# A node table with rows of 64 floats: x beside the layer-0 sum, plain scatters, and readers that add the two halves

## The edit

The table `halves1` has two rows of 32 floats for each node: `x` in the even one, and in the odd one zero or the layer-0 sum. Read as `nodes1`, it has rows of 64 floats. It is built in 26 tiles of up to 32 nodes a partition: `x` is loaded into every other 32 floats of an SBUF tile whose rest GpSimd has zeroed, and the tile is stored. The sums are scattered plainly into odd rows; a row that ends no run gets an index out of bounds and is skipped. The carry is still added. The gathers of layer 1 fetch 64 floats, and VectorE reduces the pairs to 32; the passage into the output does the same in 26 tiles, three a chunk, where it had 20 tiles of 80 partitions in the first five chunks. The first rows are put to the output behind chunk 9 of the gathers, where it was chunk 6.

```diff
@@ -54,14 +54,14 @@
 K_112R = 3 / 8
 K_112I = -1 / 8
 
-FILL_P = 80
-FILL_ROWS = 125
-COPY_PARTS = 5
-FILLS = NODES // FILL_P // FILL_ROWS
-FILL_CHUNKS = 5
+SPAN = NODES // P
+TILE_ROWS = 32
+TILES = [(j, min(TILE_ROWS, SPAN - j)) for j in range(0, SPAN, TILE_ROWS)] + [(SPAN, 1)]
+FILL_TILES = 3
+FILL_CHUNKS = -(-len(TILES) // FILL_TILES)
+PUT_LAG = 9
 TURN_SLOTS = 1
 EARLY_SLOTS = 19
-PUT_LAG = 6
 WIDE = HEADS * FEAT
 SEEDED = GROUP + 1
...
@@ -156,7 +156,8 @@
             return ctx.enter_context(nc.semaphore(name))
 
 
-        nodes1 = nc.dram_tensor("nodes1", [NODES + SLOTS, FEAT], F32).ap()
+        halves1 = nc.dram_tensor("halves1", [2 * NODES + SLOTS, FEAT], F32).ap()
+        nodes1 = halves1.rearrange("(n two) f -> n (two f)", two=2)
         key_pad = nc.dram_tensor("key_pad", [P * SORT_COLS + 1], F32).ap()
         pay_dram = nc.dram_tensor("pay_dram", [P * SORT_COLS], F32).ap()
...
@@ -238,7 +239,7 @@
         f1e = carve([2, GROUP, MUL * 5]).rearrange("p b t (v o) -> p b t v o", o=5)
         crs = carve([3, GROUP, MUL * 3]).rearrange("p b t (v o) -> p b t v o", o=3)
         carve = carver(arena0)
-        lring = carve([2, 2 * GROUP, FEAT])
+        lring = carve([2, 2 * GROUP, 2 * FEAT])
         hT = carve([2, 2 * P])
         wT = carve([2, 4 * P])
         weighted = carve([WIDE, SEEDED])
@@ -257,6 +258,7 @@
         carve = carver(arena1)
         lxc = carve([2 * GROUP, FEAT])
         lsq = carve([2 * GROUP, FEAT])
+        joined_rows = carve([2 * GROUP, FEAT])
         lh = carve([2, 2 * GROUP, FEAT])
         weight_sum = carve([WIDE, SEEDED])
 
@@ -266,7 +268,8 @@
         vsq = prods[:, 0:3 * COLS].rearrange("p (c o) -> p c o", o=3)
         vn = prods[:, 3 * COLS:6 * COLS].rearrange("p (k c) -> p k c", k=3)
         record = prods[:, 0:RECORD * COLS].rearrange("p (c k) -> p c k", k=RECORD)
-        fill = prods[0:FILL_P, 0:2 * FILL_ROWS * FEAT].rearrange("p (b n) -> p b n", b=2)
+        filled = prods[:, 0:2 * TILE_ROWS * FEAT].rearrange("p (b r f) -> p b r f", b=2, f=FEAT)
+        paired = sb("paired", [P, 2, TILE_ROWS, 2, FEAT])
 
         mean = sb("mean", [P, 2, 2 * GROUP])
         lsum = sb("lsum", [P, 2, 2 * GROUP])
...
@@ -404,6 +410,16 @@
         def windows(a, start, n):
 
             return bass.AP(tensor=a.tensor, offset=start, ap=[[COLS, n], [1, COLS + 2]])
+
+        def node_rows(a, m):
+            j, n = TILES[m]
+            if j == SPAN:
+                return a[P * SPAN:NODES].rearrange("(p r) f -> p r f", r=1)
+            return a[0:P * SPAN].rearrange("(p r) f -> p r f", r=SPAN)[:, j:j + n]
+
+        def tile_rows(a, m):
+            j, n = TILES[m]
+            return a[0:NODES - P * SPAN if j == SPAN else P, m % 2, 0:n]
 
         def chunk_cols(n):
             return bass.ds(n * GROUP, GROUP)
@@ -509,45 +525,49 @@
                 sp.dma_start(distb[:, n % 2], dist_row[chunk_cols(n)].rearrange("c p -> (c p)")
                              .partition_broadcast(HIDDEN)).then_inc(dist_bc[n % 2], DMA)
 
-            def copy_nodes(part):
-                sp.wait_ge(x_in[0], GATHERED * (part + 1))
-                some = bass.ds(part * NODES // COPY_PARTS, NODES // COPY_PARTS)
-                sp.dma_start(nodes1[some].rearrange("(a b) d -> a (b d)", a=200),
-                             x[some].rearrange("(a b) d -> a (b d)", a=200)).then_inc(copied, DMA)
-
+            def pair_load(m):
+                if m >= 2:
+                    sp.wait_ge(tile_out[m % 2], DMA * (m // 2))
+                sp.dma_start(tile_rows(paired[:, :, :, 0], m), node_rows(x, m)).then_inc(tile_in[m % 2], DMA)
+
+            def pair_store(m):
+                sp.wait_ge(tile_in[m % 2], DMA * (m // 2 + 1))
+                sp.dma_start(node_rows(nodes1, m), tile_rows(paired, m).rearrange("p r two f -> p r (two f)")
+                             ).then_inc(tile_out[m % 2], DMA)
+
+            sp.dma_start(halves1[2 * NODES:2 * NODES + SLOTS].rearrange("(a b) d -> a (b d)", a=784),
+                         x[0:SLOTS].rearrange("(a b) d -> a (b d)", a=784)).then_inc(dumps_in, DMA)
+            sp.wait_ge(zeroed, 1)
+            pair_load(0)
             for n in range(CHUNKS):
                 dist_load(n)
-                if 2 <= n < 2 + COPY_PARTS:
-                    copy_nodes(n - 2)
-            sp.dma_start(nodes1[NODES:NODES + SLOTS].rearrange("(a b) d -> a (b d)", a=784),
-                         x[0:SLOTS].rearrange("(a b) d -> a (b d)", a=784)).then_inc(copied, DMA)
+                for m in range(len(TILES)):
+                    if m // 4 + 2 == n:
+                        if m + 1 < len(TILES):
+                            pair_load(m + 1)
+                        pair_store(m)
 
             sp.wait_ge(sorting, SORT_STEPS)
             sorted_pairs(sorted_out, srcorder_in, key_ext[:], pay[:])
 
-            rows_in = nodes1[0:NODES].rearrange("(p r) d -> p (r d)", p=FILL_P)
-            rows_to = out.rearrange("(p r) d -> p (r d)", p=FILL_P)
-            width = FILL_ROWS * FEAT
-
-            def fill_load(m, b):
-                sp.dma_start(fill[:, b], rows_in[:, bass.ds(m * width, width)]).then_inc(fill_in[b], DMA)
-
-            def fill_store(m, b):
+            def fill_load(m):
+                if m >= 2:
+                    sp.wait_ge(fill_joined, m - 1)
+                sp.dma_start(tile_rows(paired, m).rearrange("p r two f -> p r (two f)"), node_rows(nodes1, m)
+                             ).then_inc(fill_in[m % 2], DMA)
+
+            def fill_store(m):
                 sp.wait_ge(fill_added, m + 1)
-                sp.dma_start(rows_to[:, bass.ds(m * width, width)], fill[:, b]).then_inc(fill_out[b], DMA)
+                sp.dma_start(node_rows(out, m), tile_rows(filled, m)).then_inc(fill_out[m % 2], DMA)
 
             sp.wait_ge(carry_out[0], DMA)
-            fill_load(0, 0)
-            fill_load(1, 1)
-            with sp.Fori(0, FILLS // 2 - 1) as i:
-                for b in range(2):
-                    fill_store(2 * i + b, b)
-                    sp.wait_ge(fill_out[b], DMA * (i + 1))
-                    fill_load(2 * i + 2 + b, b)
+            fill_load(0)
+            for m in range(len(TILES)):
+                if m + 1 < len(TILES):
+                    fill_load(m + 1)
+                fill_store(m)
             for b in range(2):
-                fill_store(FILLS - 2 + b, b)
-            for b in range(2):
-                sp.wait_ge(fill_out[b], DMA * FILLS // 2)
+                sp.wait_ge(fill_out[b], DMA * len(TILES) // 2)
                 sp.wait_ge(state_out[b], DMA * CHUNKS // 2)
             sp.wait_ge(put_out, GATHERED * CHUNKS)
             sp.wait_ge(carry_out[1], DMA)
@@ -569,6 +589,8 @@
             pool.memset(hidden[HIDDEN:HIDDEN + 1], 1.0).then_inc(prefilled, 1)
             pool.wait_ge(prefilled, 7)
             bound = pool.to_reg(NODES - 1)
+            half_bound = pool.to_reg(2 * NODES - 1)
+            pool.memset(paired[:, :, :, 1], 0.0).then_inc(zeroed, 1)
 
 
             pool.wait_ge(flagged, 1)
@@ -608,20 +630,23 @@
                                             ).then_inc(x_in[n % 2], DMA)
 
 
-            pool.wait_ge(copied, (COPY_PARTS + 1) * DMA)
+            for b in range(2):
+                pool.wait_ge(tile_out[b], DMA * len(TILES) // 2)
+            pool.wait_ge(dumps_in, DMA)
             for n in range(CHUNKS):
                 pool.wait_ge(rows_ready, n + 1)
                 if n >= 2:
                     pool.wait_ge(rows_out[n % 2], GATHERED * (n // 2))
                 for c in range(n * GROUP, (n + 1) * GROUP):
-                    pool.indirect_dma_start(nodes1, bass.IndirectOffsetOnAxis(ap=idx_dst[:, c:c + 1], axis=0),
-                                            rows[:, c], None, compute_op=ALU.add).then_inc(rows_out[n % 2], DMA)
+                    pool.indirect_dma_start(halves1, bass.IndirectOffsetOnAxis(ap=idx_dst[:, c:c + 1], axis=0),
+                                            rows[:, c], None, bounds_check=half_bound, oob_is_err=False
+                                            ).then_inc(rows_out[n % 2], DMA)
 
 
             for b in range(2):
                 pool.wait_ge(rows_out[b], GATHERED * CHUNKS // 2)
             pool.wait_ge(carried, 1)
-            pool.indirect_dma_start(nodes1, bass.IndirectOffsetOnAxis(ap=idx_carry[:, 0:1], axis=0), carry[:],
+            pool.indirect_dma_start(halves1, bass.IndirectOffsetOnAxis(ap=idx_carry[:, 0:1], axis=0), carry[:],
                                     None, compute_op=ALU.add).then_inc(carry_out[0], DMA)
 
 
@@ -629,8 +654,7 @@
 
             def gather_l(n, b):
                 if n >= 2:
-                    pool.wait_ge(l_centered, n - 1)
-                    pool.wait_ge(l_based, n - 1)
+                    pool.wait_ge(l_joined, n - 1)
                 for k, idx in enumerate((idx_src, idx_dst_s)):
                     for t in range(GROUP):
                         c = n * GROUP + t
@@ -650,12 +674,12 @@
```

(74 more changed lines are left out.)

## The program it belongs to

```python
    edge_index = jnp.stack([src, dst])
    h = jnp.maximum(_layernorm(x, axis=-1), 0.0)
    x = x + _L0_gnn_ref(h, edge_weight, edge_attr_3, edge_index, L0_gnn_w1, L0_gnn_b1, L0_gnn_w2, L0_gnn_b2)
    h = jnp.maximum(_layernorm(x, axis=-1), 0.0)
    x = x + _L1_gnn_ref(h, edge_index, L1_gnn_w, L1_gnn_fc_w, L1_gnn_fc_b, L1_gnn_bias)
    return x
# of _L0_gnn_ref: msg is made from h[src] and the edge's data
        out = jnp.zeros((features.shape[0], msg.shape[1]), dtype=features.dtype)
        out = out.at[dst].add(msg)
# of _L1_gnn_ref: softmax over the edges of one src
        msg = att[:, :, None] * hp[:, dst, :]
        agg = jax.vmap(lambda m: jax.ops.segment_sum(m, src, num_segments=n))(msg)
        out = agg.mean(axis=0) + bias
```

## Baseline

| | |
|---|---|
| median of 3 runs | 1422.26 us (1421.07 to 1423.88) |
| the profiled execution's own time | 1421.32 us |
| its span in the trace | 1419.5 us |
| GpSimd (POOL) busy | 1087.7 us, 77% of the span |
| VectorE (DVE) busy | 752.6 us, 53% |
| TensorE matmuls (PE) busy | 531.3 us, 37% |
| ScalarE (ACT) busy | 342.1 us, 24% |
| moved by DMA | 79.80 MB, mean 56 GB/s |

### Its profile

How to read it: one execution, slowest core, us unless ns; L and a number is a source line. 1 busy time by engine, 2 the same in 40 slices (tenths; PEclk the granted TensorE clock), 3 DMA queues, 4 the chain that set the end, 5 groups by cost and what they waited for, 6 DMA issues and landing times.

```text
span 1419.5 us, 10031 instructions
## 1 busy us (share of the span) xinstructions
PE 531.3 (37%) x2732; PEld 449.8 (32%) x2732; DVE 752.6 (53%) x1626; ACT 342.1 (24%) x1247; POOL 1087.7 (77%) x996
## 2 busy tenths in 40 slices
PE   1599999999011000000043434441331331331200
PEld 0388888888010000000033333331331331321200
DVE  6789999998888810000277776545135135135000
ACT  3645454551333300000022222212112112112000
POOL 6777777778888888887777777777777777777775
PEclk9999999999555555555555555555555555555555
DMA  3333341322222222224166663110110110110100
GB/s 89 106 88 91 98 124 39 101 35 9 9 9 9 16 15 9 9 9 66 36 185 187 180 192 104 41 40 12 41 40 12 41 40 13 41 40 12 39 12 10
DMA packets 62416, 79.80 MB, mean 56 GB/s; under 512 B 43572, under 2 KB 57541, under 8 KB 60372
## 3 DMA queue, kind: packets, MB, share of 16 engines
q1 hardware_dynamic: 6788, 49.61, 12.1%
q0 software_dynamic: 53552, 15.87, 11.5%
q10 hardware_dynamic: 2016, 13.65, 2.4%
HBM read 46.16 MB, written 49.28 MB: 67 GB/s over the span
## 4 chain that ended last, share of the span: by engine, by line
POOL 41%; issue 13%; DMA 0%; POOLq 0%
POOL arena L637 26%; POOL out_dram L645 13%; POOL nodes L617 1%; DMA nodes<-carry,idx_carry 0%; POOLq L151 0%; POOL end_state L666 0%; POOL out_dram L670 0%; POOL end_row L653 0%; POOLq L633 0%; POOLq L642 0%; POOLq L665 0%; POOLq L649 0%
## 5 line engine op out<-in xcount | busy, mean ns | idle before, releaser
L617 POOL DMA_INDIRECT nodes<-rows,idx_dst x196 | 309.8, 1580 | 68.4 <-issue 59.5
L606 POOL DMA_INDIRECT rows<-in_x_dram,idx_src x196 | 207.2, 1057 | 68.0 <-issue 61.1
L645 POOL DMA_INDIRECT out_dram<-rows,idx_out x196 | 191.0, 974 | 59.7 <-issue 59.7
L637 POOL DMA_INDIRECT arena<-nodes,idx_src x196 | 185.7, 947 | 63.5 <-issue 61.7
L637 POOL DMA_INDIRECT arena<-nodes,idx_dst_s x196 | 185.0, 944 | 59.7 <-issue 59.7
L1380 DVE TENSOR_REDUCE lsum<-arena 128x28 f32<-128x896 f32 x14 | 15.2, 1084 | 377.0 <-DMA arena<-nodes,idx_dst_s 377.0
L881 PE MATMUL psM<-w2p,arena 65*128 65x384 f32 x392 | 170.7, 523 | 34.0 <-DVE prods L1209 17.5
L944 PE MATMUL psR<-ident,arena 128*128 128x128 f32 x56 | 19.0, 442 | 388.7 <-DVE arena L1396 388.7
L892 PEld LDWEIGHTS psR<-prods,ident 128*128 128x128 f32 x896 | 125.1, 197 | 38.3 <-issue 2.6
L944 PEld LDWEIGHTS psR<-ident,arena 128*128 128x128 f32 x56 | 10.7, 251 | 390.7 <-issue 208.6
L892 PE MATMUL psR<-prods,ident 128*128 128x112 f32 x896 | 123.8, 278 | 0.5 <-DVE prods L1215 0.5
(11 more groups left out here) (216 smaller groups left out, 1273.7 us busy)
## 6 DMA issues: line engine op xcount, KB each, us to landing
states<-hd ACTq DMA_DIRECT2D x14, 952.0 KB, 3.9
nodes<-in_x_dram SPq DMA_DIRECT2D x5, 2500.0 KB, 10.3
prods<-nodes SPq DMA_DIRECT2D x10, 1250.0 KB, 7.8
out_dram<-prods SPq DMA_DIRECT2D x10, 1250.0 KB, 7.7
arena<-dist_row SPq DMA_DIRECT2D x14, 448.0 KB, 4.7
rows<-in_x_dram,idx_src POOLq DMA_INDIRECT x196
nodes<-in_x_dram SPq DMA_DIRECT2D x1, 3136.0 KB, 13.8
nodes<-rows,idx_dst POOLq DMA_INDIRECT x196, 3.0
```

The lines of the kernel that those rows point to most:

```text
L606: pool.indirect_dma_start(x_src[:, c], None, x, bass.IndirectOffsetOnAxis(ap=idx_src[:, c:c + 1], axis=0)).then_inc(x_in[n % 2], DMA)
L617: pool.indirect_dma_start(nodes1, bass.IndirectOffsetOnAxis(ap=idx_dst[:, c:c + 1], axis=0), rows[:, c], None, compute_op=ALU.add).then_in ...
L637: pool.indirect_dma_start(lring[:, b, k * GROUP + t], None, nodes1, bass.IndirectOffsetOnAxis(ap=idx[:, c:c + 1], axis=0)).then_inc(l_in[b ...
L645: pool.indirect_dma_start(out, bass.IndirectOffsetOnAxis(ap=idx_out[:, c:c + 1], axis=0), rows[:, c], None, bounds_check=bound, oob_is_err ...
```

## A guess before measuring

GpSimd, issuing every indirect DMA one after another, was taken to bound the kernel where the change acts. Plain scatters would save 110 to 127 us, all on the path: 1422 - 117 = 1305 us, range 1288 to 1345.

## Measured

The edit saved 7.9% of the run time.

| | before | changed |
|---|---|---|
| median | 1423.07 us of 4 runs (1421.07 to 1424.02) | 1309.70 us of 4 runs (1308.30 to 1313.35) |
| span in the trace | 1419.5 us | 1311.5 us |
| ratio | | 0.9209, 95% interval 0.9187 to 0.9231 |
| GpSimd busy | 1087.7 us | 986.0 us |
| VectorE busy | 752.6 us | 823.9 us |

The page of the changed kernel, parts 2 to 6. The three L641, L628 and L669 rows answer to those of the earlier trace rows: scatters, gathers of `x`, writes to the output.

What follows compares the result with a forecast made beforehand.

Steps and rivals of the forecast that it cites:

- GpSimd's issue bounds the stage: Layer 0 to the layer-1 gathers: GpSimd issues every indirect DMA in turn; 196 scatter-adds cost 378.2 us, all on the path.
- The price of a plain scatter: Layer-0 scatters: 1.28 to 1.37 us each, so 251 to 268 us for 196, 110 to 127 us less.
- The vanished wait: Before layer 0's scatters: idle time counted in their 378.2 us, 117 us taken off; x gathers end near 281 us.
- The table is built in time: Before the first scatter: 26 tiles at 6 to 8.5 us, 155 to 220 us in all, done before about 281 us.
- The feared way to end slower: Tile loads in 128-byte pieces cost double, 14 us a tile or more; about 1435 us; chance of slower 0.04.
- The sort stays out of the way: Sorted indices at about 498.5 us, delayed 10 to 30; scatters end near 545, leaving some 40 us of slack.
- Gathers of 256 bytes a row cost GpSimd nothing: Layer-1 gathers: fetching 256 bytes a row was expected to add no GpSimd time.
- VectorE's work stays off the path: VectorE joins the halves off the path, no size given; the rest of its layer-1 work stays about the same.

## Looking back

### Why the prediction was right, and which of its terms were off

The prediction said 1305 us, 1288 to 1345; the changed kernel takes 1309.7, for 1423.1 before. The main cause is the addition in the scatters: with it each of the 196 scatters keeps GpSimd 1.54 us busy in the median, without it 0.96 to 0.97. The kernel before with only the addition taken out took 1310.8 us; the changed kernel with only the addition put back took 1416.7.

- **GpSimd's issue bounds the stage: right, and shown by more than the row it was read from.** The forecast read this from the chain of waits and counted each scatter as its busy time and the 0.3 us of idle time before it. That chain goes back only to 638.8 us and covers 54% of the span, with 1% of it in the scatters, so it does not reach most of the stage. The runs do: in six kernels (before, changed, and four variants of them) the stretch from the first layer-1 gather to the end lay between 752.4 and 755.6 us, so what is saved ahead of it arrives at the end nearly unchanged.
- **The price of a plain scatter: right.** It was taken from neighbours of the same engine and shape, the writes to the output at 1.28 us and the gathers of `x` at 1.37, which gave 251 to 268 us for the 196, or 110 to 127 less. Measured: 203.2 busy and 61.1 idle, 264.3 us, 113.9 less. The upper neighbour was the closer one.
- **The vanished wait: sized wrong.** The forecast took 117 us off the path: the whole difference of the scatters with the idle time before them, and so with the 8.9 us that the first of them waited for the copy of `x`. It left the end of the x gathers at 281 us. They ended 7.6 us later than before: they started 3.0 us later and took 4.6 us longer, so the first scatter started only 1.1 us earlier, and 2.5 to 3.0 us earlier in three variants of the changed kernel (scatters that add again, spare rows in place of skipped ones, half of the scatters). In the profiled executions 113.9 us of the scatters less 7.6, and 1.6 us saved behind them, are the 108 us between the spans, within the rounding. The medians differ by 113.4 us, only 3.6 less than forecast, as the profiled execution of the changed kernel was the slowest of four; so the time came out nearer to the forecast than this term did. Of the 4.6 us not all need be the change's: in the kernel before with plain scatters, whose code up to there is the same, the x gathers took 2.4 us longer than before too (270.7 for 268.3). What lengthens them is not settled.
- **The table is built in time: right.** Forecast 6 to 8.5 us a tile and 155 to 220 us in all; the first load is issued at 19.0 us, the last store at 222.1 and lands within about 7, so 210 us, 8.1 a tile. The first scatter starts at 288.5 us and waits for none of it. The feared way to end slower was that loads in 128-byte pieces cost double. In the changed kernel 0.93 of the DMA engines' time moved 239 GB/s with a third of the table's bytes in such pieces (60 to 200 us); in the kernel before 0.66 moved 185 GB/s with long rows (720 to 850 us). Scaled to a full share, an estimate, that is 257 against 280 GB/s, 8% less and far from double. Other transfers ran beside both, so the 8% need not be the pieces' alone. The Trainium skill, page DMA: Bandwidth & Descriptors, in its opening table, puts the least transfer for full rate at 512 bytes; the trace agrees in direction.
- **The sort stays out of the way: right, with its times off.** The forecast had the sorted indices at 498.5 us in the kernel before, 10 to 30 us later in the changed one, and the scatters done near 545. 498.5 us is when the sorted pairs had been loaded; the last indices made of them were written at 504.8. In the changed kernel the pairs arrived 7.6 us later than before, less than forecast, the last indices were ready at 512.4 us and the scatters ended at 552.5, so 40 us of slack were left, and 45 to the first layer-1 gather. With half of the scatters left out, GpSimd waited 87.8 us for these indices and the gathers started at 513.8 us: the time fell to 1268.0 us in one run, where GpSimd's order alone would have given about 1178, an estimate from 98 scatters at 1.35 us.
- **Gathers of 256 bytes a row cost GpSimd nothing: right.** 185.8 and 185.4 us busy for the two groups, for 185.7 and 185.0 with 128 bytes.
- **VectorE's work stays off the path: right, though the forecast gave the joins no size.** The sums of the halves take 56.3 us in the passage into the output and 28.4 us on the gathered rows. The rest stays about the same, as forecast, but for the additions of the bias, 30.1 us in 26 pieces for 42.7 in 10 pieces of 80 partitions. That is 72 us more, and VectorE's busy time rose by 71.3. It cost nothing: VectorE waited 183.8 us for the layer-1 gathers behind the first of them (377.0 in all less 193.2 for the first), and waits 113.2 now (192.2 less 79.0), 70.6 less. Its new work went into waits that it had anyway, and the stretch from the first layer-1 gather to the end did not grow (753.8 for 755.0).

The rows behind the last point are of VectorE's groups (busy us, mean ns, idle before us). Before:

```profile
L1376 DVE TENSOR_TENSOR prods<-prods,psT 80x4000 f32<-80x4000 f32 x10 | 42.7, 4308 | 0.0
```

Changed:

```profile
L1406 DVE TENSOR_REDUCE prods<-paired 128x1024 f32<-128x2048 f32 (+2 forms) x26 | 56.3, 2167 | 0.0
...
L1413 DVE TENSOR_REDUCE arena<-arena 128x896 f32<-128x1792 f32 x14 | 28.4, 2032 | 192.2 <-DMA arena<-halves,idx_dst_s 192.2
L1409 DVE TENSOR_TENSOR prods<-prods,psR 128x1024 f32<-128x1024 f32 (+1 forms) x17 | 19.7, 1159 | 0.6
...
L1409 DVE TENSOR_TENSOR prods<-prods,psT 128x1024 f32<-128x1024 f32 (+1 forms) x9 | 10.4, 1151 | 0.3
```

VectorE's waits for these gathers (us in total, times, longest us), before and changed:

```profile
DVE lsum L1380 <- DMA arena<-nodes,idx_dst_s: 377.0, 12, 193.2
...
DVE arena L1413 <- DMA arena<-halves,idx_dst_s: 192.2, 13, 79.0
```

And the last sorted indices (ns min/median/max, first and last start us), before and changed:

```profile
L1353 DVE TENSOR_TENSOR idx_out<-idx_tmp,key_ext x1: 353/353/353, 504.5 to 504.5; 128x196 int32<-128x196 f32 x1
...
L1379 DVE TENSOR_TENSOR idx_out<-idx_tmp,key_ext x1: 353/353/353, 512.1 to 512.1; 128x196 int32<-128x196 f32 x1
```

What the table is for then follows: plain scatters into the old table take just as long (1310.8 us), but overwrite `x`. The second half of each row keeps `x` beside the sum, and its 44 MB of added DMA traffic and 72 us of added VectorE work lie where neither engine sets the end.

### What to carry to other kernels

An indirect DMA that adds is priced by the engine that issues it, not only by the DMA engines: where GpSimd's order is the path, give the sum a place of its own, write it plainly and let the readers add, if they have time to spare. Take the price of the new form from a neighbour with the same rows that runs beside the same load, and subtract a vanished wait only after asking what moves into its place. Before the next saving, look how far behind the path the second chain stands: here the sort was 45 us behind, and of a further cut of 130 us only 44 arrived. Rows that need no write cost GpSimd no less when they are skipped than when they are sent to a spare row (974 against 958 ns a scatter), so the bounds check can go.

### What the runs showed of the hardware

- **An adding scatter makes many more DMA packets.** The software queue has 53,552 packets with adding scatters and 31,600 with plain ones, in the old table and in the new. That is 21,952 / 196 = 112 more for each scatter of 128 rows. With 98 plain scatters fewer there are 28,464, so a plain one makes 3,136 / 98 = 32 and an adding one 144. Skipped rows make no fewer: 31,600 packets with 12% of the scattered rows skipped and with none. They come out as 983 plain indirect DMAs at 32 packets and the one adding carry at 144, so a gather makes 32 too, of 128 or of 256 bytes a row. The busy time in the median is 1542 against 958 ns; that the packets are what takes GpSimd this time is an inference. The DMA share while the scatters run fell from 0.24 to 0.05 (300 to 400 us), and their landing from 3.0 to 2.1 us in the old table. The Trainium skill, page DMA: Bandwidth & Descriptors, section "SWDGE vs HWDGE vs iDMA", says that accumulating in a DMA is for the software path on GpSimd alone, where a core computes the descriptors; the trace agrees in that the added time showed in GpSimd's busy time.
- **A memset of GpSimd held up VectorE.** The new clearing of the odd halves ran from 5.68 us for 1.89 us, and a cast of VectorE that began beside it took 1.94 us instead of 0.26. In the timeline (start us, us) of the changed kernel:

```profile
5.68 1.89 POOL L593 MEMSET paired<- 128x2048 f32 x1 [0.20 <-POOL arena L589]
...
5.74 1.94 DVE L1048 CAST dst_f<-dst_ext_i 128x196 f32<-128x196 int32 x1
```

and of the kernel before:

```profile
5.72 0.26 DVE L1024 CAST dst_f<-dst_ext_i 128x196 f32<-128x196 int32 x1
```

In all four kernels with the memset (the changed one and three variants of it) the cast took 1.93 to 1.94 us, in the two without it 0.25 to 0.26. It stands in VectorE's order ahead of the x gathers' indices, so 1.7 of the 3.0 us by which the gathers started later come from it; the other 1.3 are idle time of VectorE for which the profile shows no wait. The Trainium skill, page SBUF — State Buffer, section "SBUF: two separate sides", says that VectorE and GpSimd share a pair of ports by an exclusive lock, which VectorE needs among other cases for an operation in a two-port mode, and that the one that comes second waits for the whole instruction. No row shows in which mode the cast ran; if it was such a one, it would end with the memset, and the trace agrees: the memset, begun 0.06 us before the cast, ended at 7.57 us and the cast at 7.68.
